# Q and K transposed by block turns and a round trip over DRAM instead of by TensorE

### Which function is being tuned?

```python
x = x + xattn(layernorm(x), ctx)
x = x + moe(layernorm(x))

def xattn(h, c):
    q = rmsnorm((h @ Wq) per head, gq); k = rmsnorm((c @ Wk) per head, gk); v = c @ Wv
    p = softmax(q @ k.T / sqrt(128))          # per head
    return concat_heads(p @ v) @ Wo

def moe(x):                                   # top 2 of 8 experts, 352 wide
    logits = x @ router_w.T
    w = softmax(top2(logits))
    return sum(w_e * (silu(gate_e(x)) * up_e(x)) @ w2_e.T)
```

### Which lines change?

K and Q are no longer transposed on TensorE. VectorE turns blocks of 32x32 within each group of 32 partitions (`nc.vector.transpose`), SyncE stores the turned tile (128 rows of 2 KB) to a DRAM scratch, and four transfers bring it back with the groups exchanged, so that head dimension lies on the partitions: those of K are begun by SyncE, those of Q by ScalarE. Q is turned straight out of PSUM, and its tile interleaves the four heads, so that the score matmul reads its stationary operand with a step of four elements. K's scaling is split: GpSimd multiplies the scale of the rows by the weights (gq*gk), VectorE multiplies K by it. Everything behind the transposes moves one unit later: scores two units after Q, attention times V three, output product three; the drain of the passes grows from 2 to 4 units and from 6 to 7. Logits are computed by scalar_tensor_tensor and in five pieces, buffers are laid together to make room, and the order on each engine is new.

```diff
+    q_moved, k_moved = (nc.dram_tensor(f"{n}_moved", (2, P, 512), F32).ap() for n in "qk")
-            q_sb, k_sb = sb("q_sb", [P, 512]), sb("k_sb", [P, 512])
-            qT, kT = sb("qT", [P, 512]), sb("kT", [P, 512])
+            k_sb = sb("k_sb", [P, 512])
+            q_blocks, qT = sb("q_blocks", [P, 2, 4, 32, 4]), sb("qT", [P, 2, 4, 32, 4])
+            k_blocks, kT = sb("k_blocks", [P, 2, 4, 4, 32]), sb("kT", [P, 2, 4, 4, 32])
-                DRAIN = 6 if route else 2
+                DRAIN = 7 if route else 4
+                def fetch(eng, m, moved, sent, to, landed):
+                    wait(eng, sent, (m.u + 1) * 16)
+                    by_quadrant = moved[m.s].rearrange("(i c) (j x) -> j c i x", i=4, j=4)
+                    for part in range(4):
+                        eng.dma_start(to[part * 32:part * 32 + 32, m.s, :, :, :].rearrange("p i a b -> p i (a b)"),
+                                      by_quadrant[part]).then_inc(landed[m.s], 16)
# SyncE, in unit u
+                    def send(m, blocks, turned, moved, sent):
+                        wait(sp, turned, m.u + 1)
+                        sp.dma_start(moved[m.s], blocks[:, m.s, :, :, :].rearrange("p j a b -> p (j a b)")
+                                     ).then_inc(sent, 16)
+                        if there(u, 1):
+                            send(Quad(it, n - 1), q_blocks, q_turned, q_moved, q_sent)
+                            fetch(sp, Quad(it, n - 1), k_moved, k_sent, kT, k_here)
...
+                        if there(u):
+                            send(Quad(it, n), k_blocks, k_turned, k_moved, k_sent)
# TensorE
-                            wait(pe, kt_out, u)
-                            wait(pe, qt_out, u)
-                            four(lambda c: pe.matmul(ps_s[:, c], qT[:, c], kT[:, c], start=True, stop=True)
+                            wait(pe, q_here[m.s], (m.before + 1) * 64)
+                            wait(pe, k_here[m.s], (m.before + 1) * 64)
+                                mm = pe.matmul(ps_s[:, h * P:(h + 1) * P].rearrange("p (i r) -> p i r", i=4),
+                                               qT[:, m.s, :, :, h].rearrange("p i r -> p (i r)"),
+                                               kT[:, m.s, :, h, :], start=True, stop=True)
-                            four(lambda c: pe.transpose(ps_kt[:, c], k_sb[:, c], ident[:, :])).then_inc(kt_mm, 1)
-                            four(lambda c: pe.transpose(ps_qt[:, c], q_sb[:, c], ident[:, :])).then_inc(qt_mm, 1)
# ScalarE
+                        if there(u, 1):
+                            fetch(act, Quad(it, n - 1), q_moved, q_sent, qT, q_here)
-                            nc.scalar.activation(q_sb[:, :], ps_q[:, :], ACT.Copy).then_inc(q_out, 1)
-                            nc.scalar.activation(kT[:, :], ps_kt[:, :], ACT.Copy, scale=gqk[:, 2:3]).then_inc(kt_out, 1)
-                            nc.scalar.activation(qT[:, :], ps_qt[:, :], ACT.Copy).then_inc(qt_out, 1)
# VectorE
+                    def turn(rows, m, blocks, sent):
+                        wait(dve, sent, (m.u - 1) * 16)
+                        return nc.vector.transpose(blocks, rows.rearrange("p (h j c) -> p h j c", h=4, j=4))
+                            turn(ps_q[:, :], m, q_blocks[:, m.s, :, :, :].rearrange("p j r h -> p h j r"), q_sent
+                                 ).then_inc(q_turned, 1)
...
-                            nc.vector.tensor_tensor(heads4(k_sb[:, :]), heads4(ps_k[:, :]), over_heads(rs[:, 0:4]),
-                                                    ALU.mult).then_inc(k_scaled, 1)
+                            nc.vector.tensor_tensor(k_sb[:, :], ps_k[:, :], k_sb[:, :], ALU.mult
+                                                    ).then_inc(k_scaled, 1)
+                            turn(k_sb[:, :], m, k_blocks[:, m.s, :, :, :].rearrange("p j h r -> p h j r"), k_sent
+                                 ).then_inc(k_turned, 1)
-                            ins = nc.vector.tensor_tensor_reduce(
-                                out=junk_dve[:, e % (E // 2), :], in0=xn2[:, q.s, :], in1=rw_b[:, e, :], scale=1.0, scalar=0.0,
-                                op0=ALU.mult, op1=ALU.add, accum_out=logits[:, e:e + 1])
+                            ins = nc.vector.scalar_tensor_tensor(
+                                out=junk_dve[:, e % 4, :], in0=xn2[:, q.s, :], scalar=1.0, in1=rw_b[:, e, :],
+                                op0=ALU.mult, op1=ALU.mult, accum_out=logits[:, e:e + 1])
# GpSimd
+                            pool.wait_ge(norm_step, (u + 1) * NORM)
+                            nc.gpsimd.tensor_tensor(
+                                heads4(k_sb[:, :]), over_heads(rs[:, 0:4]),
+                                g_rows[:, 2:3, :].broadcast_to([P, 4, P]), ALU.mult).then_inc(k_factor, 1)
```

More of the change, by code:

```diff
@@ L75, in __init__ @@
         self.there = not isinstance(round_, int) or 0 <= self.b < count
+class Quad:
+    def __init__(self, round_, n):
+        self.u, self.s, self.before = round_ * 4 + n, n % 2, round_ * 2 + n // 2
 def heads4(ap):
@@ L193, in build @@
             w_raw = sb("w_raw", [P, RAW, DIM])
-            x_in, res_in = sb("x_in", [P, 2, DIM]), sb("res_in", [P, 2, DIM])
-            xn = sb("xn", [P, DIM])
+            rw_b = w_raw
+            assert RAW == E
+            ln_room = sb("ln_room", [P, 4, DIM])
+            x_in, xn, junk_dve = ln_room[:, 0:2, :], ln_room[:, 2, :], ln_room
+            res_in = sb("res_in", [P, 2, DIM])
             xT_h, xT_l = (sb(f"xT_{s}", [P, 2, NXC, P], F32R) for s in "hl")
             cT_h = sb("cT_h", [P, 2, NCC, P], F32R)
[L198 to L201, removed]
+            VB = 4
+            v_sb = sb("v_sb", [P, VB, 512])
+            x_rows = sb("x_rows", [P, 4, DIM])
+            x1, xn2 = x_rows[:, 0:2, :], x_rows[:, 2:4, :]
             c_in = sb("c_in", [P, 2, NCC, P])
             one = sb("one", [P, 1, 1])
-            junk_act = sb("junk_act", [P, 4, P])
+            junk_act = sb("junk_act", [P, 8, P])
             ss = sb("ss", [P, 10])
@@ L276, in _ @@
                         dve.wait_ge(g_in, 32)
-                        nc.vector.tensor_tensor(gqk[:, 2:3], gqk[:, 0:1], gqk[:, 1:2], ALU.mult).then_inc(setup_done, 1)
+                        nc.vector.tensor_tensor(g_rows[:, 2, :], g_rows[:, 0, :], g_rows[:, 1, :], ALU.mult
+                                                ).then_inc(setup_done, 1)
                     @block.sync
                     def _(sp):
-                        sp.dma_start(gqk[:, 0:1], gq.rearrange("(p o) -> p o", o=1)).then_inc(g_in, 16)
-                        sp.dma_start(gqk[:, 1:2], gk.rearrange("(p o) -> p o", o=1)).then_inc(g_in, 16)
+                        for i, g in enumerate((gq, gk)):
+                            sp.dma_start(g_rows[:, i, :], g.rearrange("(o d) -> o d", o=1).broadcast_to([P, D])
+                                         ).then_inc(g_in, 16)
             TG = iota_t.shape[1]
@@ L424, in sems @@
                     return [sem(n) for n in names.split()]
-                ps_q, ps_k, ps_v, ps_qt, ps_kt, ps_s, ps_po, ps_y = (
+                ps_q, ps_k, ps_v, ps_qt, ps_s, ps_pt, ps_o, ps_y = (
                     ctx.enter_context(nc.psum_tensor(f"{n}_{pass_}", [P, 512], F32))
-                    for n in ("ps_q", "ps_k", "ps_v", "ps_qt", "ps_kt", "ps_s", "ps_po", "ps_y"))
+                    for n in ("ps_q", "ps_k", "ps_v", "ps_qt", "ps_s", "ps_pt", "ps_o", "ps_y"))
                 x_here, c_here, res_here = sems("x0 x1"), sems("c0 c1"), sems("res0 res1")
@@ L436, in attention_pass @@
                 w_hi, w_lo = sems("w_hi w_lo")
[L438 to L444, removed]
+                k_mm, v_mm, q_mm, s_mm, pt_mm, o_mm, wo_mm = sems("k_mm v_mm q_mm s_mm pt_mm o_mm wo_mm")
+                k_sq, q_sq, v_out, rs_ln, rs_guess, exp_done, pt_out, o_hi = sems(
+                    "k_sq q_sq v_out rs_ln rs_guess exp_done pt_out o_hi")
+                k_turned, q_turned, k_factor = sems("k_turned q_turned k_factor")
+                q_sent, k_sent = sems("q_sent k_sent")
+                q_here, k_here = (sems(f"{n}0 {n}1") for n in ("q_here", "k_here"))
                 norm_step, max_done, bias_done, k_scaled, rden_done, o_lo = sems(
                     "norm_step max_done bias_done k_scaled rden_done o_lo")
-                xt_lo, ln1_step, first_step, y_added = sems("xt_lo ln1_step first_step y_added")
+                y_added, = sems("y_added")
+                if first_pass:
+                    xt_mm, xt_hi, xt_lo, ln1_step, first_ln, first_guess, first_step = sems(
+                        "xt_mm xt_hi xt_lo ln1_step first_ln first_guess first_step")
                 if route:
@@ L496, in xt_copies, with load_x, load_xt, load_c @@
                                  part[:, q.s, :, :].bitcast(F32)) for i, part in enumerate((xT_h, xT_l))]
[L498 to L505, removed]
+                    def load_x(q):
+                        wait(sp, ln1_step, (q.b - 1) * LN)
```

(172 more changed lines are left out.)

165 lines of the change are left out of this document (49 added, 116 removed).

### What does the profiler show before the change?

The page is one execution under the profiler, slowest core; times in us unless marked ns, Lnnn a source line. Parts: engine busy times, 40 slices in busy tenths (PEclk is TensorE's granted clock), DMA queues, the critical chain, the costliest instruction groups (busy, mean ns, idle before and its releaser), DMA issues. The chain is left out here.

```text
span 3974.9 us, 83436 instructions
## 1 busy us (share of the span) xinstructions
PE 3884.6 (98%) x22180; PEld 3379.6 (85%) x22181; DVE 2086.8 (52%) x6804; ACT 2363.0 (59%) x8922; POOL 1143.0 (29%) x1054
## 2 busy tenths in 40 slices
PE   7999999999999997999999999999996999999999
PEld 6888888888888886888888888888885999999998
DVE  4343333333334334777777777777775333333333
ACT  6777777777777776777777777777772222222222
POOL 1222222222222221233233233233232333333333
PEclk9999999999999998999999999999997999999999
DMA  5222222222222223222233223233224655555543
GB/s 166 81 80 91 94 80 82 92 80 80 95 90 80 86 80 121 70 76 77 69 76 82 69 76 77 69 76 82 69 69 131 129 115 120 116 108 110 97 73 54
DMA packets 231568, 354.55 MB, mean 89 GB/s; under 512 B 47439, under 2 KB 92495, under 8 KB 231376
## 3 DMA queue, kind: packets, MB, share of 16 engines
q1 hardware_dynamic: 177728, 286.35, 24.5%
q0 software_dynamic: 34336, 67.28, 9.5%
q10 hardware_dynamic: 19440, 0.15, 0.2%
HBM read 202.78 MB, written 154.55 MB: 90 GB/s over the span
## 5 line engine op out<-in xcount | busy, mean ns | idle before, releaser
L1038 POOL TENSOR_TENSOR p_sb<-p_sb,rden 128x512 f32<-128x512 f32 x256 | 322.2, 1258 | 2159.4 <-DVE rden L978 2159.4
L782 ACT ACTIVATE p_sb<-ps_s,sbias,sscale 128x128 f32<-128x128 f32 x1024 | 454.9, 457 | 52.5 <-DVE sbias L960 52.5
L1007 DVE TENSOR_TENSOR slots<-ps_po,slots 128x512 fp32r<-128x512 f32 x256 | 177.0, 691 | 485.2 <-ACT slots L809 483.1
L865 DVE CUSTOM_DVE_ANT_0 junk_dve<-xn,rw_b 128x512 f32<-128x512 f32 x512 | 425.0, 874 | 2.3
L603 PE MATMUL ps_y<-slots 128*128 128x512 f32 x1024 | 422.1, 412 | 4.2 <-DVE slots L1007 3.5
L603 PE MATMUL ps_q<-slots,xT_h 128*128 128x512 f32 x1024 | 410.9, 401 | 0.0
L605 PE MATMUL ps_y<-slots 128*128 128x512 f32 x1024 | 402.1, 393 | 0.0
L735 ACT ACTIVATE junk_act<-ps_k 128x128 f32<-128x128 f32 x1024 | 268.6, 277 | 222.5 <-PE ps_k L605 222.5
L605 PE MATMUL ps_q<-slots,xT_l 128*128 128x512 f32 x1024 | 400.7, 391 | 0.0
L604 PE MATMUL ps_y<-slots 128*128 128x512 f32 x1024 | 400.2, 391 | 0.0
L604 PE MATMUL ps_q<-slots,xT_h 128*128 128x512 f32 x1024 | 399.8, 390 | 0.0
(11 more groups left out here) (174 smaller groups left out, 10225.0 us busy)
## 6 DMA issues: line engine op xcount, KB each, us to landing
slots<-w_parts SPq DMA_DIRECT2D x64, 352.0 KB, 3.6
x_in<-in_x SPq DMA_DIRECT2D x64, 256.0 KB, 4.2
c_in<-in_ctxT SPq DMA_DIRECT2D x128, 128.0 KB, 3.5
res_in<-in_x SPq DMA_DIRECT2D x64, 256.0 KB, 2.9
xT_parts<-xT_h SPq DMA_DIRECT2D x64, 256.0 KB, 4.3
xT_parts<-xT_l SPq DMA_DIRECT2D x64, 256.0 KB, 4.2
x_half<-x SPq DMA_DIRECT2D x64, 256.0 KB, 3.1
xT_h<-xT_parts SPq DMA_DIRECT2D x64, 256.0 KB, 2.7
```

The source lines that it names most:

```text
L782: ins = nc.scalar.activation(p_sb[:, c], ps_s[:, c], ACT.Exp, bias=sbias[:, h:h + 1], scale=sscale[:, h:h + 1], accum_out=den[:, h:h + 1])
L865: ins = nc.vector.tensor_tensor_reduce(out=junk_dve[:, e % (E // 2), :], in0=xn2[:, q.s, :], in1=rw_b[:, e, :], scale=1.0, scalar=0.0, op0 ...
L1007: nc.vector.tensor_tensor(oT_l[:, :], ps_po[:, :], oT_h[:, :].bitcast(F32), ALU.subtract).then_inc(o_lo, 1)
L1038: nc.gpsimd.tensor_tensor(heads4(p_sb[:, :]), heads4(p_sb[:, :]), over_heads(rden[:, :]), ALU.mult).then_inc(p_scaled, 1)
```

### How long did it take before?

| | us |
|---|---|
| time (three runs) | 3974.75 (3972.34 to 3974.95) |
| span of the profiled execution | 3974.9 |
| TensorE matmul busy | 3884.6 (98%) |
| ScalarE busy | 2363.0 (59%) |
| VectorE busy | 2086.8 (52%) |
| GpSimd busy | 1143.0 (29%) |

### What did the forecast say?

TensorE was taken to bound the attention; 3974.75 less 111 (first pass) and 45 (second), plus 10 for drains, gave about 3829 us, put at 3820 for one matmul switch fewer; range 3735 to 3960 us.

### What happened to the run time?

Slower: a run takes 1.2% more time than it did.

The changed kernel takes 4021.66 us (median of four runs, 4019.54 to 4023.72) against 3974.85 us before: a ratio of 1.0119, 95% interval 1.0105 to 1.0133. It is 46.8 us slower where 3820 us had been forecast.

A forecast was written before the change was run, and what follows sets the result against it.

The forecast's parts named there:

- The step that failed: TensorE, both passes: without the eight transposes (0.87 us) a unit falls from 11.34 to about 10.5 us, 223 us over 256 units.
- VectorE as the tighter engine: Second pass: VectorE's 8.7 us plus two 0.7 us turns make 10.1 of 10.5; waits and GpSimd's product keep units near 11.0.
- The loop over DRAM: Loop through ScalarE, scores to next scores: estimated at 9 us, with 1.4 for issues and 2.7 for landing; just fits 10.5.
- The longer drains: Drains of the two passes: the longer ones were to cost about 10 us in all.
- The way to a slower kernel: Strided turns and late Q make VectorE or the DRAM loop exceed 11.34 us, say 11.8: about 4090 us; chance of slower 0.13.

### Why was the prediction wrong?

**The main cause.** To bring the heads of Q back by transfers with long runs, the change interleaves the four heads, and the score matmul then takes every fourth float32 of a row as its stationary operand. Each of its eight weight loads a unit takes 330 ns where it took 192, and the scores of a unit 1.78 us where they took 0.80. That is 0.98 us on TensorE, which was and stayed the engine that paces the kernel, against 0.87 us for the transposes taken off it: the gain of 223 us that had been counted on over 256 units was gone, and the units together took 17 us more than before. The larger part of the loss, 27.5 of the 44.6 us by which the two traces differ, lies in the stretches in which the two passes drain. With this operand read without a step and nothing else changed the kernel took 3881.9 us instead of 4021.7; with the step put into the kernel before, by itself, that one took 4190.7 instead of 3975.4. The Trainium skill, page "Advanced Engine Details and Errata", section "SBUF Cachelines", says that SBUF has lines of 16 bytes and that at least two accesses must fall on one line to hide the latency; the runs agree with that rule, as a load with a step of two float32 takes 196 ns and one with a step of four 324. The page "SBUF — State Buffer", section "Door 1: The DMA port swizzle", counts up to four fp32 as a step that is free; the measurement differs and decides: those 324 ns at a step of four stand against 192 without a step.

**The step that failed: the eight transposes take 0.87 us of TensorE, so a unit falls from 11.34 to about 10.5 us.** The size was right and the conclusion failed. The sum took TensorE's other work as unchanged. The stepped read of the scores' operand, which the diff shows and the description of the change names, has no term in it: it was put at nothing without a reason, and it measured 0.98 us a unit. Steps appear in the prediction only for VectorE's writes. With the stepped read taken away and half of the logits' work left out to relieve VectorE, the units of the second pass did fall to 10.5 us and the kernel to 3775 us.

**VectorE as the tighter engine, which would hold the second pass near 11.0 us a unit.** As a bound of the changed kernel this was wrong, as a second bound right and too mild. With half of the logits' work left out and all else as changed, the time stayed at 4022 us, so VectorE did not set it. With Q read without a step, VectorE did: the first pass gained, the second stayed at 11.4 us a unit, with VectorE busy 740 of 800 us, and the kernel fell by another 107 us when half of the logits' work was left out too. The term that was mis-sized is Q's turn. VectorE had been put at 8.7 us a unit plus two turns of 0.7 us, 10.1 us; it came to 10.6 (735.66 us in a stretch of 800 with 69.5 units of the second pass). K's turn took the 0.71 us assumed, Q's 1.11 us, and 0.72 when it writes without a step, which alone was worth 45 us once TensorE was out of the way.

GpSimd's new product slows what VectorE does beside it, as the timeline of the kernel with Q read without a step shows (start, us, engine, line, operation):

```profile
2221.43 1.04 POOL L1101 TENSOR_TENSOR k_sb<-rs,g_rows 128x512 f32<-128x512 f32 x1 [6.64 <-DVE rs L874]
2221.47 1.55 DVE L908 SCALAR_TENSOR_TENSOR ln_room<-x_rows,w_raw 128x512 f32<-128x512 f32 x1
```

The same logit operation takes 0.69 us where GpSimd is idle, as at 2211.17 us of the same trace. This happens once in nearly every unit of the second pass, right after the norm that releases both, to a logit operation or to the scaling of the layernorm. But it is hardly new: in the kernel before, 124 logit operations were slowed beside GpSimd's scaling of the probabilities. The groups from 1800 to 2600 us (busy us, mean ns), the kernel before and then the changed one:

```profile
L865 DVE CUSTOM_DVE_ANT_0 junk_dve<-xn,rw_b 128x512 f32<-128x512 f32 x280 | 233.8, 879 | 1.2
L847 DVE TENSOR_SCALAR xn<-x,ln,rs 128x512 f32<-128x512 f32 x35 | 18.7, 533 | 0.0
```

```profile
L908 DVE SCALAR_TENSOR_TENSOR ln_room<-x_rows,w_raw 128x512 f32<-128x512 f32 x278 | 222.8, 827 | 1.2
L888 DVE TENSOR_SCALAR x_rows<-x_rows,ln,rs 128x512 f32<-128x512 f32 x35 | 45.2, 1292 | 0.0
```

The logits have become cheaper and the scaling dearer, together by 15.5 us in some 70 units, about 0.2 us a unit more. No kernel was run without GpSimd's product, so what it costs the whole is not measured. The Trainium skill, "SBUF — State Buffer", section "SBUF: two separate sides", describes a pair of ports that a GpSimd operation which reads SBUF and a VectorE operation with two SBUF inputs hold in turn, for a whole instruction each; the timeline agrees with that, as VectorE's operation, begun 0.04 us after GpSimd's, ended 0.55 us after it.

**The loop over DRAM, estimated at 9 us, so that it just fits.** Its length was not measured, but as far as the fit goes it held: the transfers did not limit the changed kernel. Landings were 2.1 to 2.2 us where 2.7 had been assumed, while an issue by ScalarE took 0.45 us (median) where 0.34 had been. In the 800 us from the middle of the second pass TensorE waited 0.2 us for Q's transfers; of its 18.1 us of such waits in the whole run, 16.6 lie in the first 600 us and around the change of passes. In the kernel with Q read without a step they came to 21.5 us. The DMA share of the second pass rose from 0.30 to 0.53 without becoming a limit.

**The longer drains, put at about 10 us.** They were put at little more than a third of what was measured, 27.5 us. The change of passes, from the last K product of the first pass to the first of the second, takes 51.2 us where it took 37.4, and from the last K product to the experts it is 73.8 us where it was 60.1. These 27.5 us, the 17 us of the units and some tenths at the start and the end make up the difference between the two traces, 44.6 us. With Q read without a step the change of passes still takes 50.0 us, so it is not the stepped read that lengthens it. No kernel was run with the old drains; that the added units are the cause is argued, not shown.

**The way to a slower kernel** that had been named, turns with strided writes and a late return of Q, was not the one by which it came. The strided write of the turn is real, but it lies on VectorE, in the shadow of TensorE.

### What carries over to other kernels?

When work is moved off the engine that sets the time, read what the diff changes in that engine's other instructions, operand patterns first: an equal number of matmuls of equal shape took 0.98 us more a unit for a step in the stationary operand. A layout made to please a transfer is paid for at each later read of it; a step of two, put into the kernel before, cost 6 us where a step of four cost 215. And when the first bound is lifted, ask for the second: here 107 of the 247 us that the two edits gave together stayed hidden behind VectorE, 92% busy, until it was relieved too. Last, count what a deeper pipeline adds at the end of each pass: the two stretches in which this one drains grew by 27.5 us, and all its units together by 17.

### What did the runs show of the hardware?

A step of four float32 in SBUF is dear on all three engines on which it was seen: TensorE's weight load 192 to 330 ns, ScalarE's copy of 128x512 from PSUM with stepped writes 589 to 1080 ns, VectorE's turn of 128x512 716 to 1109 ns. At a step of two the load takes 196 and the copy 628 ns. K's moving operand in four runs of 32 costs TensorE nothing that shows: with Q read without a step a matmul of the scores had the 275 ns of the kernel before again, where the changed kernel's took 397.

A scores block takes 1.66 us with the step put into the kernel before and 1.78 us in the changed kernel, where another block of float32 matmuls stands ahead of it. Why these two differ was not tried.
